# At most two scatters of expert rows in flight on GpSimd, each waiting for the one two in front

## The chip, the cores and the metric

The kernel runs on one core of one Trainium2 chip, in a single launch. The metric is the device time in microseconds (us). The engines of the core are named TensorE (PE in the profile, with PEld for its weight loads), VectorE (DVE), ScalarE (ACT), GpSimd (POOL) and SyncE (SP). SyncE, ScalarE and GpSimd also issue DMAs; those of GpSimd here are indirect ones, which gather or scatter 128 rows by a list of indices.

## What is computed

Two layers over a graph of 3125 nodes with 256 features and 50000 edges: graph attention, a mixture of experts, a graph convolution, and attention over slices. The change lies in the mixture of experts:

```
logits = flat @ router_w.T
probs = softmax(logits, axis=-1)
topk_probs, topk_idx = top_k(probs, TOP_K)              # TOP_K = 2 of 8 experts
topk_probs = topk_probs / (sum(topk_probs) + 1e-09)
h = silu(einsum('nc,ehc->neh', flat, w1)) * einsum('nc,ehc->neh', flat, w3)
y = einsum('neh,ech->nec', h, w2)
out = einsum('ne,nec->nc', gates, y)                    # x = x + out
```

## The kernel before

The program is a chain of phases, each a block in which every engine has its own instruction list, ordered by semaphores written out by hand. `experts_phase` (line 1756) comes after the router and before the graph convolution (`sum_phase`).

The router has sorted the 2 x 3125 chosen pairs of node and expert by expert, and cut them into NI = 56 items of 128 rows, each with rows of one expert alone; unused rows of an item have an index out of bounds and are skipped. In `experts_phase`:

- GpSimd gathers the rows of each item from the table `xn_tab` in HBM (`gather_x`, line 1742), one indirect DMA for an item. Up to 4 are in flight, since gather i waits for gather i - 4 on one of 4 semaphores. Between them and behind them it splits the weights of one expert after the other into a high and a low part (`split`, line 1747), each as soon as TensorE has done with the slot that they go to.
- TensorE, ScalarE and VectorE run through the 56 items in a software pipeline (`item`, lines 1907, 1961 and 2015): transpose x, multiply by w1 and w3 (`go_up`, line 1868 in the profile), silu and gate, transpose h (line 1878), multiply by w2 (`go_down`, line 1889).
- ScalarE copies the result of item i from PSUM over the x rows of that item (`keep_y`, line 1948) and counts up `y_kept`.
- GpSimd, behind its last split, scatters the rows of item i to the table `y_tab` in HBM (line 1833), one indirect DMA for an item, as soon as `y_kept` says that the item is there. All 56 count up one semaphore, `y_out`, by 16 each.
- SyncE and ScalarE wait until all 56 have landed (lines 1808 and 1975). Then they load `y_tab` back in node order (lines 141 and 142), VectorE adds the two gated rows of each node to the residual (line 2032), and the normalized rows of the next layer are stored.

So the order on GpSimd's list is: gathers and the first split, six more splits, then the 56 scatters.

Of the kernel before, what the change touches and what calls it, by code (L numbers as in the profile page):

```python
# [26 lines left out]
N, C, E = 3125, 256, 50000  # L27
# [36 lines left out]
class Kernel:  # L64
# [10 lines left out]
    def sem(self, name):  # L75
        s = self.nc.semaphore(name)
        if self.opened is None:
            return self.ctx.enter_context(s)
        self.opened.append(self.layer.enter_context(s))
        return self.opened[-1]  # L80
# [57 lines left out]
def move(eng, out, in_, landed):  # L138

    eng.dma_start(out[0:MOST], in_[0:MOST]).then_inc(landed, 16)
    eng.dma_start(out[MOST:P], in_[MOST:P]).then_inc(landed, 16)
# [350 lines left out]
def norm_roots(k, act, deviations, roots, tiles=slice(0, NT), turn=1):  # L493
    act.wait_ge(deviations, turn)
    k.nc.scalar.activation(k.rstd[:, tiles], k.rstd[:, tiles], ACT.Sqrt).then_inc(roots, 1)
# [5 lines left out]
NI = (2 * N + NE * (M - 1)) // M  # L501
# [1240 lines left out]
def gather_x(k, pool, i):  # L1742
    pool.indirect_dma_start(out=k.x_row(i), out_offset=None, in_=k.xn_tab,
                            in_offset=bass.IndirectOffsetOnAxis(ap=k.slot_token[:, i:i + 1], axis=0)).then_inc(k.x_in[i % XAHEAD], 16)

def split(k, pool, r):

    raw, high, low = k.staged[:, :], k.weights[:, r % WSLOTS, 0:TCOLS], k.weights[:, r % WSLOTS, TCOLS:2 * TCOLS]  # L1750
    pool.wait_ge(k.staged_in, 16 * r + 16)
    k.steps["pool"](pool, k.nc.gpsimd.tensor_copy(high, raw))  # L1752
    k.nc.gpsimd.tensor_tensor(low, raw, high, ALU.subtract).then_inc(k.w_split, 1)

def experts_phase(k):
# [6 lines left out]
    with ctx:  # L1763
# [7 lines left out]
        ht = [[sb(f"ht{part}{a}", [128, 3, M], F32R) for part in ("high", "low")] for a in range(2)]  # L1771
        x_in = k.x_in
        slot_free = sem("slot_free")
        y_out = k.gather_sem("e_y_out")
        x_turned, x_high, x_kept = (sem(n) for n in ("x_turned", "x_high", "x_kept"))
        up, silued, h_made, h_turned, h_high, h_kept = (sem(n) for n in ("up", "silued", "h_made", "h_turned", "h_high", "h_kept"))
        down, y_kept = sem("down"), sem("y_kept")
# [19 lines left out]
        @block.sync  # L1797
        def _(sp):
            sp.wait_ge(first_low, 3)
            sp.sem_inc(k.w_split, 1)  # L1800
            for r in range(1, NE):
                sp.wait_ge(k.w_split, r)
                e = sp.value_load(k.load_expert[0:1, r:r + 1], min_val=0, max_val=NE - 1)
                sp.dma_start(k.staged[:, :], k.w_tab[bass.ds(e, 1), :, :].rearrange("a p w -> (a p) w")).then_inc(k.staged_in, 16)
                if r >= WSLOTS:
                    sp.wait_ge(down, sp.value_load(k.load_after[0:1, r - WSLOTS:r - WSLOTS + 1], min_val=1, max_val=2 * NI + 2))
                    sp.sem_inc(slot_free, 1)  # L1807
            sp.wait_ge(y_out, 16 * NI)
            for g in range(GROUPS):
                move(sp, ys[:, 0, g * TB:(g + 1) * TB, :], y_rows[:, 0, g * TB:(g + 1) * TB, :], ys_in[g])  # L1810
            table = k.xn_tab.rearrange("(t p) c -> p t c", p=P)
            for g in range(GROUPS):
                last = (g + 1) * TB
                sp.wait_ge(by_act, min(last, 3 * TB + 4))
                if last > 3 * TB + 4:
                    sp.wait_ge(by_dve, last - 3 * TB - 4)
                move(sp, table[:, g * TB:last, :], xn[:, g * TB:last, :], out_done)
            sp.wait_ge(out_done, 32 * GROUPS)

        @block.gpsimd  # L1820
        def _(pool):
            for i in range(XHEAD, NI):
                if i >= X:
                    pool.wait_ge(x_in[i % X], 16 * (i // X))
                gather_x(k, pool, i)
                if i == 15:
                    split(k, pool, 1)
            for r in range(WSLOTS, NE):
                pool.wait_ge(slot_free, r - WSLOTS + 1)
                split(k, pool, r)  # L1830
            for i in range(NI):
                pool.wait_ge(y_kept, i + 3)
                pool.indirect_dma_start(out=k.y_tab, out_offset=bass.IndirectOffsetOnAxis(ap=k.slot_row[:, i:i + 1], axis=0),  # L1833
                                        in_=k.x_row(i), in_offset=None, bounds_check=2 * N - 1, oob_is_err=False).then_inc(y_out, 16)

        def steps(start, item, finish):

            start()
            for i in range(1, NI):  # L1840
                item(i)
            finish()
# [83 lines left out]
        @block.scalar  # L1926
        def _(act):
            act.sem_inc(y_kept, 2)

            def keep_x(i, s):  # L1930
                act.wait_ge(x_turned, i + 1)
                act.wait_ge(up, 2 * i)
                nc.scalar.copy(xt[s][0][:, :, :].rearrange("p a m -> p (a m)"), TURN[:, 0:2 * M]).then_inc(x_high, 1)

            def silu(n, a):
                act.wait_ge(up, n + 3)
                act.wait_ge(h_made, n + 1)
                nc.scalar.activation(gated[a][:, 0:HH[a]], UP[a][:, 0:HH[a]], ACT.Silu).then_inc(silued, 1)  # L1938

            def keep_h(n, a):  # L1940
                act.wait_ge(h_turned, n + 3)
                act.wait_ge(down, n + 1)
                nc.scalar.copy(ht[a][0][:, 0:2, :].rearrange("p b m -> p (b m)"), TH[:, 0:2 * M])
                nc.scalar.copy(ht[a][0][0:TAIL[a], 2, :], TH[0:TAIL[a], 2 * M:3 * M]).then_inc(h_high, 1)

            def keep_y(i, s):
                act.wait_ge(down, 2 * i + 4)
                nc.scalar.copy(k.x_row(i), DOWN[s][:, 0:C]).then_inc(y_kept, 1)  # L1948

            def start():  # L1950
                act.wait_ge(k.staged_in, 16)
                for raw, high, low in firsts:
                    nc.scalar.copy(high, raw).then_inc(first_high, 1)
                act.wait_ge(x_turned, 1)
                nc.scalar.copy(xt[0][0][:, :, :].rearrange("p a m -> p (a m)"), TURN[:, 0:2 * M]).then_inc(x_high, 1)
                silu(0, 0)
                silu(1, 1)
                keep_x(1, 1)
                keep_h(0, 0)

            def item(i):
                silu(2 * i, 0)
                keep_h(2 * i - 1, 1)
                silu(2 * i + 1, 1)
                if i < NI - 1:
                    keep_x(i + 1, (i + 1) % 2)
                keep_h(2 * i, 0)
                keep_y(i - 1, (i - 1) % 2)

            def finish():  # L1970
                keep_h(2 * NI - 1, 1)
                keep_y(NI - 1, 1)

            steps(start, item, finish)
            act.wait_ge(y_out, 16 * NI)
            for g in range(GROUPS):
                move(act, ys[:, 1, g * TB:(g + 1) * TB, :], y_rows[:, 1, g * TB:(g + 1) * TB, :], ys_in[g])
            for half in range(2):
                norm_roots(k, act, deviations, roots, slice(*HALVES[half]), half + 1)
                act.wait_ge(scaled, half + 1)  # L1980
                for t in range(*BY_ACT[half]):
                    nc.scalar.activation(xn[:, t, :], k.res[:, t, :], ACT.Identity, bias=shift[:, t:t + 1], scale=k.rstd[:, t:t + 1]).then_inc(by_act, 1)
# [425 lines left out]
def build(nc, out, **arrays):  # L2408
    ctx = ExitStack()
    with ctx:  # L2410
# [20 lines left out]
        with ExitStack() as ffn:  # L2431
            k.weights = k.sb("weights", [128, WSLOTS, 2 * TCOLS], F32R, ffn)
            k.staged = k.sb("staged", [128, TCOLS], F32, ffn)
            k.staged_in, k.w_split = k.sem("staged_in"), k.sem("w_split")
            k.x_head = k.sb("x_head", [M, XHEAD, C], F32, ffn)
            k.x_row = lambda i: k.x_head[:, i, :]
            k.x_in = [k.gather_sem(f"x_in{s}") for s in range(XAHEAD)]
            router_phase(k)
            experts_phase(k)
# [36 lines left out]
```

## Time and profile before

| | us |
|---|---|
| median of 3 runs | 2350.78 (2350.32 to 2355.63) |
| the profiled execution | 2338.2 |
| its span, from the first to the last instruction | 2336.5 |
| mean granted TensorE clock, share of full speed | 0.746 |
| TensorE matmuls busy | 1364.2 (58%) |
| GpSimd busy | 1107.1 (47%) |
| VectorE busy | 875.7 (37%) |
| the 56 scatters on GpSimd, busy and idle before them | 54.6 and 87.9 |

The share of busy time is an average over phases with different limits, so it says little on a change in one phase. The expert phase lies between about 940 and 1500 us of the span. Instructions are named by their line in the kernel, and by the tile that they write and those that they read.

### The profile page before, as it was taken

To read this page: it belongs to the slowest core of one execution; us is meant where nothing else is said; L and a number is where in the kernel's file an instruction comes from. 1 tells how busy PE (TensorE), PEld (TensorE's weight loads), DVE (VectorE), ACT (ScalarE), POOL (GpSimd) and SP (SyncE) were. 2 spreads that over 40 slices of the span, in tenths; PEclk is the share of its full clock that TensorE was granted. 3 is DMA by queue.
4 is the path that set the end of the run, shared out by engine and by line. 5 is a ranking of instruction groups with operands and counts; after the bars stand their busy time and mean duration, and the time that the engine had idled before them with its cause. 6 is when DMAs were issued, how large, how long until landed. Compare 5 with 4: busy or idle time off the path is not lost. (4 is left out here: it accounts for less than half of the span.)

```text
span 2336.5 us, 22834 instructions
## 1 busy us (share of the span) xinstructions
PE 1364.2 (58%) x6532; PEld 1126.1 (48%) x6532; DVE 875.7 (37%) x1746; ACT 574.4 (25%) x1256; POOL 1107.1 (47%) x1087
## 2 busy tenths in 40 slices
PE   2424555554556166649999667032645354667988
PEld 1313434343345145639999557021434242456867
DVE  6433323333334477403333122700222222235863
ACT  1122332332334013213333122210212121232320
POOL 4276756666661500563222731176666656631530
PEclk7755777776778565769999779565767676778999
DMA  5384867776786503331211111732233323310002
GB/s 130 94 218 121 278 196 241 244 257 210 237 267 207 149 9 91 124 80 39 76 39 39 57 41 48 193 105 86 84 92 87 90 83 87 95 50 1 0 1 55
DMA packets 156898, 268.78 MB, mean 115 GB/s; under 512 B 26654, under 2 KB 119871, under 8 KB 155663
## 3 DMA queue, kind: packets, MB, share of 16 engines
q1 hardware_dynamic: 97027, 132.55, 18.0%
q0 software_dynamic: 46320, 124.26, 17.9%
q10 hardware_dynamic: 13438, 10.56, 2.0%
q8 instruction: 59, 0.97, 0.2%
q14 instruction: 54, 0.44, 0.1%
HBM read 170.08 MB, written 98.14 MB: 115 GB/s over the span
## 5 line engine op out<-in xcount | busy, mean ns | idle before, releaser
L1193 PE MATMUL bank<-sum_held,sum_hot 128*125 128x256 f32 x992 | 288.0, 449 | 370.2 <-issue 217.8
L1175 POOL DMA_INDIRECT sum_rows<-xn_tab,src_e x392 | 372.4, 950 | 256.3 <-issue 115.2
L790 POOL DMA_INDIRECT gat_rows<-xh_tab,src_e x364 | 348.0, 956 | 186.2 <-issue 104.2
L1193 PEld LDWEIGHTS bank<-sum_held,sum_hot 128*125 128x125 f32 x992 | 218.1, 225 | 437.5 <-issue 349.1
L863 PE MATMUL bank<-gat_rows,gat_same 128*128 128x264 f32 x784 | 269.9, 488 | 206.3 <-issue 122.8
L863 PEld LDWEIGHTS bank<-gat_rows,gat_same 128*128 128x128 f32 x784 | 174.9, 244 | 255.7 <-issue 200.0
L1868 PE MATMUL bank<-weights,e_xthigh 128*128 x896 | 226.6, 335 | 62.4 <-issue 57.0
L1203 ACT COPY sum_held<-sum_rows 128x1024 f32 x124 | 125.8, 1043 | 485.2 <-DMA dst_pad<-dstq 361.1
L1223 DVE TENSOR_TENSOR sums<-sums,bank 125x256 f32 x124 | 52.1, 420 | 432.2 <-DMA dst_pad<-dstq 310.2
L907 ACT COPY gat_outs<-bank 128x528 f32<-128x528 f32 x196 | 116.3, 599 | 338.0 <-PE bank L863 209.4
L1868 PEld LDWEIGHTS bank<-weights,e_xthigh 128*128 128x128 f32 x896 | 158.4, 197 | 71.2 <-issue 71.2
L1998 DVE TENSOR_TENSOR e_h<-e_gated,bank 128x342 f32<-128x342 f32 x112 | 57.1, 509 | 339.4 <-ACT e_gated L1938 326.1
L1868 PE MATMUL bank<-weights,e_xtlow 128*128 x448 | 147.1, 328 | 13.7 <-issue 13.7
L1889 PE MATMUL bank<-weights,e_hthigh 128*128 (+2 forms) x672 | 135.5, 297 | 0.3 <-DVE e_htlow L2003 0.3
L816 DVE TENSOR_TENSOR_SCAN bank<-gat_masks,bank 112x128 f32<-112x128 f32 x28 | 12.0, 428 | 315.8 <-remote 217.9
L1938 ACT ACTIVATE e_gated<-bank 128x342 f32<-128x342 f32 x112 | 51.0, 456 | 267.3 <-PE bank L1868 224.8
L1752 POOL CAST weights<-staged 128x4264 fp32r<-128x4264 f32 x7 | 26.3, 3756 | 190.5 <-SPq L1807 190.5
L827 DVE TENSOR_TENSOR gat_rows<-gat_rows,bank 128x1792 f32<-128x1792 f32 x56 | 110.3, 2009 | 0.8 <-ACT bank L899 0.8
L1889 PEld LDWEIGHTS bank<-weights,e_hthigh 128*128 128x128 f32 (+2 forms) x672 | 104.2, 192 | 0.5 <-issue 0.5
L1868 PEld LDWEIGHTS bank<-weights,e_xtlow 128*128 128x128 f32 x448 | 88.1, 197 | 18.7 <-issue 18.7
L1889 PE MATMUL bank<-weights,e_htlow 128*128 x336 | 95.1, 283 | 1.9 <-issue 1.9
L1833 POOL DMA_INDIRECT y_tab<-e_x,slot_row x52 | 50.6, 972 | 86.8 <-ACT e_x L1948 74.6
(497 smaller groups left out, 2396.8 us busy)
## 6 DMA issues: line engine op xcount, KB each, us to landing
parts<-gat_outs SPq DMA_DIRECT2D x27, 1904.0 KB
staged<-w_tab SPq DMA_DIRECT2D x8, 2132.0 KB
w_tab<-w_stage SPq DMA_DIRECT2D x16, 682.0 KB
w_raw<-in_L_ffn_w_dram SPq DMA_DIRECT2D x16, 640.0 KB
gat_rows<-xh_tab,src_e POOLq DMA_INDIRECT x392
sum_rows<-xn_tab,src_e POOLq DMA_INDIRECT x392
w_tab<-w_stage SPq DMA_DIRECT2D x8, 768.0 KB
w_raw<-in_L_ffn_w_dram SPq DMA_DIRECT2D x8, 682.0 KB
```

The source lines that it names most:

```text
L790: pool.indirect_dma_start(out=rows[b % R][:, t, :], out_offset=None, in_=k.xh_tab, in_offset=bass.IndirectOffsetOnAxis(ap=k.src_e[:, b * S ...
L827: v.tensor_tensor(f, f, weight[b % 2][:, t0 * H:t1 * H].rearrange("p (t h a) -> p t h a", h=H, a=1).to_broadcast([EP, SB // 2, H, D]), ALU ...
L863: m = nc.tensor.matmul(k.pairs[duo % DUOS][:, t % 2, 0:sums_w], same[b % 2][:, t, :], rows[b % R][:, t, 0:sums_w], start=True, stop=True)
L907: nc.scalar.copy(outs[b % 2][:, t:t + 2, 0:sums_w], k.pairs[duo % DUOS][:, :, 0:sums_w]).then_inc(taken, 1)
L1175: pool.indirect_dma_start(out=rows[:, at // IP % (RING * GPAIRS), at % IP, :], out_offset=None, in_=k.xn_tab, in_offset=bass.IndirectOffse ...
L1193: m = nc.tensor.matmul(k.ps[s][0:P, 0:C], hot[g % 2][:, s, c, :], held[:, s, c, :], start=(c == 0), stop=(c == IP - 1))
L1203: nc.scalar.copy(held_pair(n), pair).then_inc(staged, 1)
L1223: v.tensor_tensor(into, into, k.ps[s][0:P, 0:C], ALU.add).then_inc(added, 1)
L1868: last = nc.tensor.matmul(bank[:, 0:HH[a]], xt[s][px][:, c, :], part(slot, up_at(m, pw, c) + HB[a], 128, HH[a]), start=(n == 0), stop=(n = ...
L1889: m = nc.tensor.matmul(DOWN[s][:, 0:C], ht[a][ph][0:rows, b, :], part(slot, down_at(pw, 3 * a + b), rows, C), start=(a == 0 and n == 0), s ...
L1938: nc.scalar.activation(gated[a][:, 0:HH[a]], UP[a][:, 0:HH[a]], ACT.Silu).then_inc(silued, 1)
L1998: v.tensor_tensor(h[a][:, 0:HH[a]], gated[a][:, 0:HH[a]], GATE[a][:, 0:HH[a]], ALU.mult).then_inc(h_made, 1)
```

## The change

One semaphore for all scatters becomes two that are used in turn. From the third scatter on, GpSimd waits before each until the scatter two in front has landed: scatter i counts up `y_out[i % 2]`, and scatter i - 2 is the (i // 2)th on that semaphore. Those who wait for all scatters wait for both semaphores, one after the other, 28 scatters on each.

```diff
-        y_out = k.gather_sem("e_y_out")
+        y_out = [k.gather_sem(f"e_y_out{s}") for s in range(2)]
 ...
         @block.sync
-            sp.wait_ge(y_out, 16 * NI)
+            for half in range(2):
+                sp.wait_ge(y_out[half], 16 * (NI // 2))
 ...
         @block.gpsimd
             for i in range(NI):
                 pool.wait_ge(y_kept, i + 3)
+                if i > 1:
+                    pool.wait_ge(y_out[i % 2], 16 * (i // 2))
                 pool.indirect_dma_start(out=k.y_tab, out_offset=bass.IndirectOffsetOnAxis(ap=k.slot_row[:, i:i + 1], axis=0),
-                                        in_=k.x_row(i), in_offset=None, bounds_check=2 * N - 1, oob_is_err=False).then_inc(y_out, 16)
+                                        in_=k.x_row(i), in_offset=None, bounds_check=2 * N - 1, oob_is_err=False).then_inc(y_out[i % 2], 16)
 ...
         @block.scalar
-            act.wait_ge(y_out, 16 * NI)
+            for half in range(2):
+                act.wait_ge(y_out[half], 16 * (NI // 2))
```

## Rows read from the trace of the kernel before

**Rows 1.** The page: TensorE's busy tenths in 40 slices of the span.
```profile
PE   2424555554556166649999667032645354667988
```

**Rows 2.** Timeline of GpSimd: start, duration, line, tiles, count, idle before and releaser.
```profile
1306.99 1.03 POOL L1833 DMA_INDIRECT y_tab<-x_head,slot_row  x1 [0.16 <-issue]
...
1336.46 0.97 POOL L1833 DMA_INDIRECT y_tab<-e_x,slot_row  x1 [0.30 <-issue]
...
1362.01 0.97 POOL L1833 DMA_INDIRECT y_tab<-e_x,slot_row  x1 [0.31 <-issue]
1374.53 0.97 POOL L1833 DMA_INDIRECT y_tab<-e_x,slot_row  x1 [11.55 <-ACT e_x L1948]
...
1444.77 0.97 POOL L1833 DMA_INDIRECT y_tab<-e_x,slot_row  x1 [5.79 <-ACT e_x L1948]
1448.31 0.97 POOL L1833 DMA_INDIRECT y_tab<-e_x,slot_row  x1 [2.56 <-ACT e_x L1948]
```

**Rows 3.** Timeline of ScalarE, the copies of finished items (line 1948) alone.
```profile
1307.59 0.37 ACT L1948 COPY e_x<-bank 128x256 f32<-128x256 f32 x1 [0.47 <-PE bank L1889]
1354.85 0.37 ACT L1948 COPY e_x<-bank 128x256 f32<-128x256 f32 x1 [23.27 <-remote]
...
1380.81 0.37 ACT L1948 COPY e_x<-bank 128x256 f32<-128x256 f32 x1 [0.46 <-PE bank L1889]
...
1436.86 0.37 ACT L1948 COPY e_x<-bank 128x256 f32<-128x256 f32 x1 [0.46 <-PE bank L1889]
1443.63 0.37 ACT L1948 COPY e_x<-bank 128x256 f32<-128x256 f32 x1 [0.51 <-PE bank L1889]
1447.16 0.37 ACT L1948 COPY e_x<-bank 128x256 f32<-128x256 f32 x1 [2.16 <-PE bank L1889]
```

**Rows 4.** Windows: stretch, its length, busy us (instructions) of each engine, clock, DMA.
```profile
474.10:494.20 20.10, 12.74 (x43) 8.92 (x43) 7.04 (x9) 6.08 (x15) 13.41 (x15) 0.67 0.79 262
1280.00:1306.00 26.00, 26.00 (x188) 25.38 (x187) 8.26 (x24) 8.12 (x28) 12.29 (x2) 1.00 0.01 2
1307.00:1314.40 7.40, 7.40 (x55) 7.14 (x53) 1.86 (x6) 1.37 (x5) 5.88 (x6) 1.00 0.25 89
1314.40:1363.00 48.60, 10.34 (x36) 8.13 (x35) 1.55 (x4) 1.73 (x5) 37.00 (x39) 0.56 0.26 92
1363.00:1367.00 4.00, 1.14 (x3) 0.55 (x3) 0.00 (x0) 0.00 (x0) 0.00 (x0) 0.50 0.09 33
1367.00:1374.50 7.50, 4.52 (x19) 3.98 (x19) 2.41 (x7) 2.40 (x8) 0.00 (x0) 0.50 0.00 0
...
1000.30:1042.50 42.20, 10.06 (x35) 8.07 (x35) 1.55 (x4) 1.73 (x5) 27.89 (x30) 0.57 0.38 96
```

**Rows 5.** Timeline of TensorE in the burst, one matmul of many.
```profile
1337.34 0.45 PE L1868 MATMUL bank<-weights,e_xthigh 128*128 x1 [1.73 <-issue]
```

**Rows 6.** Timeline behind the last scatter: SyncE's first load of y_tab.
```profile
1450.41 0.40 SPq L141 DMA_DIRECT2D weights<-y_tab  x1
```

**Rows 7.** Windows, as rows 4, of tenths of a us; the last two columns are DMA.
```profile
1338.50:1338.60 0.10, 0.00 (x0) 0.00 (x0) 0.00 (x0) 0.00 (x0) 0.10 (x1) 0.50 0.01 0
1338.60:1339.10 0.50, 0.00 (x0) 0.29 (x1) 0.00 (x0) 0.00 (x0) 0.20 (x2) 0.50 0.00 0
...
1450.00:1450.10 0.10, 0.00 (x0) 0.00 (x0) 0.00 (x0) 0.00 (x0) 0.00 (x0) 0.50 0.04 1
```

**Rows 8.** DMA queues from 1307 to 1363 us: packets, MB, share of 16 engines.
```profile
q0 software_dynamic: 2064, 5.10, 26.1%
q8 instruction: 1, 0.02, 0.1%
```

**Rows 9.** Timeline of GpSimd in the edge stage, first gathers of two groups of 14.
```profile
474.14 0.95 POOL L790 DMA_INDIRECT gat_rows<-xh_tab,src_e  x1 [2.32 <-remote]
...
494.17 0.95 POOL L790 DMA_INDIRECT gat_rows<-xh_tab,src_e  x1 [2.70 <-remote]
```

**Rows 10.** Line 1329 on GpSimd's sequencer: count, min/median/max ns, first and last start.
```profile
L1329 POOLq EVENT_SEMAPHORE_RANGE_CLEAR  x73: 2/38/850, 794.8 to 813.9; - x73
```

## The prediction

> **What bounds the kernel now.** I read from the whole to the place. In the page's 40 slices of 58.4 us, TensorE is busy to 9 tenths or more in slices 19 to 22, in the expert stage, and falls to 6 in the 23rd and 24th (1285 to 1402 us) [rows 1]. The timeline of GpSimd shows what else happens there: the scatters of expert rows can't begin before the last weight split is done, so the first starts at 1306.99 us; 44 of them then leave without a break until 1362.01 us, (1362.01 - 1306.99) / 43 = 1.28 us apart, each 0.97 us of work and a gap of 0.30 us that waits for nothing; from 1374.53 us on each of the last 12 waits for ScalarE's copy of its item [rows 2]. Those copies show the damage: undisturbed they come every (1436.86 - 1380.81) / 8 = 7.01 us, but after the one at 1307.59 us the next comes at 1354.85 us [rows 3]. The windows give TensorE's part: 188 matmuls in 26 us (7.23 per us) before the burst, still 55 in its first 7.4 us, then 36 in 48.6 us, and only 3 in the 4 us after the burst [rows 4]. In that stretch most matmuls come one at a time, as the one at 1337.34 us, and what they waited for is "issue", no semaphore and no data [rows 5]. So while GpSimd issues indirect DMAs without a pause, the other engines hardly issue at all, with a delay of some 7 us at the start. The same shows behind the gathers of x at 1000 us [rows 4], where the change does nothing.
>
> What it costs: from the copy at 1307.59 us to the last at 1447.16 us lie 13 items. At the undisturbed pace these are 11 x 7.01 and the last two's 6.77 and 3.53 [rows 3], together 87.4 us; they took 139.6, so **52 us** are lost. All of it is on the path: SyncE issues the loads of y_tab 2.10 us after the last scatter starts [rows 6], and nothing after them can begin earlier. In the burst TensorE did (55 + 36 + 3) / 7.23 = 13.0 us of the 87.4, so 74.4 were left at about 1363 us, and the remaining 9.8 us until 1447.16 are the recovery (TensorE slow until 1367 us, then at a granted clock of 0.50, which is 1.2 GHz, until 1374.5 us) [rows 4].
>
> **The change, part by part.** It removes nothing: the same 56 scatters move the same rows. It adds 54 waits on GpSimd, one wait each on SyncE and ScalarE, and one semaphore.
>
> The added waits of SyncE and ScalarE: the first asks for scatter 54, which started 3.5 us before scatter 55 [rows 2], the second for scatter 55, as today. One more satisfied wait lies in front of a wait of 2.10 us, so it is hidden by that; if it were not, it would cost less than the 0.30 us that a whole issue step of GpSimd takes [rows 2]. I take 0.
>
> The added waits of GpSimd, in the tail: for each of the last 12 the one two in front started at least 10 us before [rows 2], so only the instruction itself counts, once, at the last scatter: 0 to 0.30 us. I take 0. What is queued behind each such wait on GpSimd is only the next scatter, and nobody waits for a single scatter, only for all; the x rows are written again only after the loads of y_tab.
>
> The added waits in the burst are where it decides. When does the scatter two in front land? The scatter that starts at 1336.46 us has its last packets between 1338.5 and 1338.6 us, then its DMA engines are empty until the next one's: 2.04 to 2.14 us [rows 2, 7]. The last scatter's packets end before 1450.1 us and SyncE starts at 1450.41 us [rows 6, 7], so a waiter is released at most 0.4 us later. That makes 2.1 to 2.5 us from start to release. Today scatter i starts 2 x 1.28 = 2.56 us after scatter i - 2. **So even now there are hardly more than two in flight**; the bursts don't pile up in the DMA engines, whose packets take 26.1% of their time [rows 8]. From the release to the start of the next scatter GpSimd needs no less than its gap of 0.30 us, and no more than the 0.78 us that it took at the end, where ScalarE's copy ended at 1447.16 + 0.37 = 1447.53 us and the scatter started at 1448.31 us [rows 2, 3]. Two scatters then take 2.4 to 3.28 us: a period between today's 1.28 us (the wait is never felt) and 1.64 us. The trace has no such pair of waits on GpSimd; I take the middle, **1.45 us**, since the wait falls due (2.1 to 2.5 us) just when the engine comes free (1.28 + 0.97 = 2.25 us), and will block in some scatters and not in others.
>
> The Trainium skill, DMA: Bandwidth & Descriptors, section on the anatomy of one DMA on the gpsimd path, puts the time of such a DMA at about 2.0 us plus its bytes over 436 GB/s. An estimate by that is 2.3 us for 128 rows of 1 KB, and two in flight then allow one scatter every 1.15 us: the limit would never be felt and the sum would be 0. The trace's 2.1 to 2.5 us agrees.
>
> What a longer period gives TensorE: today it keeps 36 / 48.6 / 7.23 = 0.10 of its pace at one DMA per 1.28 us. The nearest row with a slower flow is the edge stage, where 14 gathers and a pause make 20.03 us (1.43 us per gather on average) [rows 9] and TensorE issued 43 matmuls in 20.1 us, 0.30 of the pace [rows 4]. A line through both, over the number of DMAs per us, is f = 0.10 + 2.38 x (0.783 - 1/T). It is an estimate: the edge stage may have wanted no more. For T = 1.45 us f is 0.32. The burst lasts until the scatters have caught up with the items: x / 1.45 = 43 + (7.4 + 0.32 (x - 7.4)) / 7.01, so x = 68 us instead of 56. TensorE does 7.4 + 0.32 x 60.5 = 26.8 us in it, 60.6 are left, and with the same recovery the last copy comes at 1307 + 68 + 9.8 + 60.6 = 1445.4 us, some 2 us earlier than today. At T = 1.28 us it is 0, at T = 1.64 us (f = 0.51, x = 81) some 7 us earlier. **The gain of a thinner flow is almost eaten by the longer time that it flows.** Sum: -2 us, bounds 0 and -7. The profiled execution took 2338.2 us (span 2336.5); the median of the runs, 2350.8, lies 12.6 us above, and I carry the difference over: 2348.5.
>
> **The rivals.** A: *starved all the same, and longer* (the slower side). If f doesn't rise with the period but stays 0.10 until the flow really pauses, each us that the burst is stretched is lost. T = 1.34 us gives x = 60 and +4 us, 1.45 gives 65 and +9, 1.64 gives 74 and +17; above 1.41 us it is slower by more than a measurement tells. For it: TensorE is back only 4 us after the burst ended [rows 4]. Against it: in the edge stage pauses of 2.3 and 2.7 us were enough for the engines to go on [rows 4, 9].
>
> B: *GpSimd's added waits are themselves stretched.* In the join stage 73 clears of semaphores, a 38 ns instruction of the same sequencer, were spread over 19.1 us beside its gathers, 0.26 us each, the longest 0.85 us [rows 10]. With 0.26 us on top of 1.64, T is 1.9 us, f = 0.71, x = 102 and the end 16 us earlier; with 0.85 the scatters themselves last until 1307 + 55 x 2.3 = 1433.5 us, 15 us earlier. Against it: the register move in front of each scatter shows no such stretch, since the gap stays 0.30 us all through the burst [rows 2].
>
> C: *the stall goes altogether*, since two in flight no longer shut out what the engines need. Then the 13 items end at 1307.6 + 87.4 = 1395.0 us and the last scatter starts near 1396 us (T up to 1.62 us allows that): -52 us. Against it: two in flight is nearly what there is, and the transfers don't fill the engines. What would have to be shut out is instruction fetch: only one packet of instructions came in the 56 us [rows 8]. Here the engine goes on, if at a tenth of its pace, all through [rows 4, 5], which doesn't look like it.
>
> D: *nothing happens*: the wait is always met in time, T stays 1.28 us, 0 us.
>
> **How the numbers follow.** A measurement of this kernel can't tell 0.3%, 7 us, from no change. Forecast 0.47 (0.44 within 7 us, 0.03 faster), A 0.20 (0.05 within, 0.15 slower), B 0.18 and C 0.10 (faster), D 0.05 (within). Faster 0.31, same 0.54, slower 0.15. The range reaches from B (-16, with some room for its price, 2328) to A at 1.5 us (+12, 2363); outside are C and the tails of A and B, together under 0.2. The likeliest case alone is 2343 to 2351.
>
> **What would show it.** Right: scatters in the burst 1.3 to 1.6 us apart, some gaps longer than 0.30 us and put down to a DMA; the burst ends near 1375 us; matmuls per us in it between 1 and 3.5; the loads of y_tab start between 1443 and 1451 us. A: the same gaps but still about 0.7 matmuls per us, loads after 1454 us. B: scatters 1.9 us apart or more. C: copies of items every 7 us right through. D: rows 2 again. I am wrong if the time of one release is not some 0.3 to 0.8 us, or if the starvation hangs on something else than the rate of GpSimd's DMAs.

## The result and the profile after

Before 2348.52 us (median of 10 runs), after **2305.44 us** (9 runs): the ratio is 0.9815, 95% interval 0.9791 to 0.9838. That is 43 us or 1.9% faster, where 2 us were forecast and the range ended at 2328 us; the interval excludes no change, and leaves open whether it is 2%. The profiled execution took 2289.93 us, 48 us less than that of before.

The scatters on GpSimd, one stretch of the timeline and its end (columns as [rows 2]):
```profile
1336.91 0.97 POOL L1836 DMA_INDIRECT y_tab<-e_x,slot_row  x1 [0.98 <-ACT e_x L1951]
1338.18 0.97 POOL L1836 DMA_INDIRECT y_tab<-e_x,slot_row  x1 [0.30 <-issue]
1340.14 0.97 POOL L1836 DMA_INDIRECT y_tab<-e_x,slot_row  x1 [0.98 <-DMA y_tab<-e_x,slot_row]
1341.42 0.97 POOL L1836 DMA_INDIRECT y_tab<-e_x,slot_row  x1 [0.31 <-issue]
...
1401.41 0.98 POOL L1836 DMA_INDIRECT y_tab<-e_x,slot_row  x1 [0.30 <-issue]
```
The waits bind in every second scatter: a gap of 0.3 us, then one of 0.98. (The first row names ScalarE's latest copy as what ended its gap, but the item of that scatter had been copied before 1308 us, so it is a landing there too.) A pair takes 1341.42 - 1338.18 = 3.24 us, and with some longer gaps the 56 scatters run from 1307.45 to 1401.41 us, 1.71 us apart on average.

The copies of finished items on ScalarE, which answer to [rows 3]:
```profile
1308.02 0.37 ACT L1951 COPY e_x<-bank 128x256 f32<-128x256 f32 x1 [0.47 <-PE bank L1892]
1315.01 0.37 ACT L1951 COPY e_x<-bank 128x256 f32<-128x256 f32 x1 [0.46 <-PE bank L1892]
...
1391.85 0.37 ACT L1951 COPY e_x<-bank 128x256 f32<-128x256 f32 x1 [0.52 <-issue]
1395.39 0.37 ACT L1951 COPY e_x<-bank 128x256 f32<-128x256 f32 x1 [2.17 <-PE bank L1892]
```
And the windows, as [rows 4]:
```profile
1307.00:1314.40 7.40, 7.40 (x56) 7.21 (x55) 2.82 (x9) 2.81 (x11) 4.71 (x6) 1.00 0.20 71
1314.40:1363.00 48.60, 48.60 (x348) 47.19 (x348) 16.38 (x49) 16.34 (x55) 27.52 (x29) 1.00 0.20 69
```
Where 36 matmuls ran in 48.6 us there are now 348, at the full clock. The stall is gone, not thinned: from the copy at 1308.02 to the last one the 13 items take 87.4 us, exactly the undisturbed sum of the prediction. SyncE's first load of y_tab, as [rows 6], moved from 1450.41 us to here:
```profile
1403.58 0.40 SPq L141 DMA_DIRECT2D weights<-y_tab  x1
```
That is 46.8 us earlier, and 8 us after the last copy instead of 3: the end is now bound by the scatters, which are 6 us behind the items. The other stall, behind the gathers of x [rows 4], is untouched: copies at 994.61 and 1040.50 us.

### The profile page after: what moved, and what is told of

It reads as the page before. It is cut to its first block and busy times, and to the rows that moved or that the text cites. A ratio compares the mean times of both kernels' runs of the same rounds, so it can differ in the third digit from the quotient of the medians.

```text
span 2288.2 us, 22890 instructions
## 1 busy us (share of the span) xinstructions
PE 1354.8 (59%) x6532; PEld 1120.9 (49%) x6532; DVE 875.1 (38%) x1746; ACT 575.4 (25%) x1256; POOL 1109.4 (48%) x1087
## 5 line engine op out<-in xcount | busy, mean ns | idle before, releaser
L585 PE MATMUL bank<-ident,w_raw 128*128 128x128 f32 (+3 forms) x288 | 66.0, 348 | 25.8 <-ACT w_stage L594 14.5
```

The source lines that it names most:

```text
L585: t = self.k.nc.tensor.transpose(bank[0:rows, at:at + w], x, self.k.ident[0:x.shape[0], 0:x.shape[0]])
```

## The experiments

Stages ahead of the experts differ by up to 25 us between executions (the first gather of x starts between 934 and 959 us). Runs of one execution are therefore compared by the **stage**: from the start of the first gather of x to the start of the last scatter, read from the timeline of GpSimd. The stage still holds the stall behind the gathers of x, which also differs between executions: in the runs that change neither the gathers nor the order, 363 to 371 us pass from the first gather to the first scatter (365 before, 371 in e1, e4 and e15). The column "scatters", from the start of the first scatter to that of the last, is free of that. "Share" is TensorE's matmuls per us in the dense scatters, over the 7.23 of [rows 4].

| run | scatters apart, us | share | scatters, us | stage, us | stage against before |
|---|---|---|---|---|---|
| before | 1.28 | 0.10 | 141.3 | 506.0 |  |
| after, two in flight | 1.28 and 1.95, mean 1.71 | 0.99 | 94.0 | 457.9 | -48.1 |
| e1, three in flight | mostly 1.28 | 0.13 | 141.5 | 512.5 | +6.5 |
| e6, one in flight | 3.24 | 0.99 | 179.0 | 541.7 | +35.7 |
| e5, short clear | 1.27 | 0.11 | 140.9 | 504.8 | -1.2 |
| e9, clear of 128 columns | 1.36 | 0.13 | 140.2 | 503.1 | -2.9 |
| e10, of 256 | 1.47 | 0.57 | 120.3 | 483.7 | -22.3 |
| e15, of 384 | 1.57 | 0.99 | 88.7 | 459.3 | -46.7 |
| e3, clear of 16, waited for | 1.87 | 0.99 | 103.5 | 467.7 | -38.3 |
| e2, of 256, waited for | 2.08 | 0.99 | 114.5 | 479.1 | -26.9 |
| e4, a drain every 14 | 1.28, then 3.2 to 4.0 | see there | 131.6 | 502.2 | -3.8 |
| e14, half of the rows | 1.28 | 0.11 | 142.0 | 505.5 | -0.5 |
| e7, spread, no limit | 1.28 in sevens | see there |  | 488.6 | -17.4 |
| e8, spread, two in flight | 1.3 to 2.8, some 3.8 to 7.6 |  |  | 452.5 | -53.5 |
| e11, gathers limited too | as after |  | 95.0 | 443.1 | -62.9 |
| e12, e8 and e11 together | as e8 |  |  | 434.5 | -71.5 |
| e13, e12 and an earlier split | as e8 |  |  | 415.8 | -90.2 |

**Is it the wait, or what the wait does to the rate?** e1 keeps semaphores and waits, but lets three be in flight:
```diff
-        y_out = [k.gather_sem(f"e_y_out{s}") for s in range(2)]
+        y_out = [k.gather_sem(f"e_y_out{s}") for s in range(3)]
...
-                if i > 1:
-                    pool.wait_ge(y_out[i % 2], 16 * (i // 2))
+                if i > 2:
+                    pool.wait_ge(y_out[i % 3], 16 * (i // 3))
```

> The limit is raised from two scatters in flight to three, with three semaphores in turn. R (the rate is what counts: at one scatter per 1.28 us the other engines are starved, at one per 1.6 us not): the third scatter in front started 3.84 us ago, and a landing with the step to the next start costs some 3.25 us in the trace of the changed kernel, so no wait is ever felt, scatters are 1.28 us apart again, TensorE stalls as in the kernel before, and the profiled execution takes about 2338 us. W (a wait for a landing, on GpSimd and whatever it costs, is what lets the other engines in): some 2290 us as with two in flight, the copies of items every 7 us.

The stall is back. The copies:
```profile
1325.46 0.37 ACT L1951 COPY e_x<-bank 128x256 f32<-128x256 f32 x1 [0.47 <-PE bank L1892]
1356.47 0.37 ACT L1951 COPY e_x<-bank 128x256 f32<-128x256 f32 x1 [15.82 <-remote]
1388.78 0.40 ACT L1951 COPY e_x<-bank 128x256 f32<-128x256 f32 x1
```
Two items took 63 us, and the scatters as long as before (141.5 us; the stage is 6.5 us longer through its gathers). Seven of the scatters start 1.7 to 2.7 us behind the one in front, one of them put down to a landing and the others to "issue" (e5 has such gaps too, without any wait); this was not enough. A wait as such frees nothing (W falls).

e2 and e3 have no limit at all, only something for GpSimd to do in between:
```diff
                 pool.wait_ge(y_kept, i + 3)
+                k.steps["pool"](pool, nc.gpsimd.memset(pace[:, :], 0.0))
```

> The kernel before, with no limit and one semaphore; instead GpSimd clears a 128 x 256 scratch tile in front of every scatter and waits for that, some 0.3 to 0.6 us, so that scatters are 1.6 to 1.9 us apart. R (rate): no stall, the copies of items every 7 us, about 2290 us (up to 2303 if the scatters are 1.9 us apart and so end later than the items). W (only a wait for a landing helps): the stall stays and lasts longer, 56 items' scatters in 1.6 us each: 2338 us or more, up to 2355.

> As the run with the long clear, but a 128 x 16 tile, so that scatters are 1.4 to 1.5 us apart: the period of my forecast. R as a line (my prediction's f): TensorE keeps about 0.32 of its pace, last copy 2 us earlier than before, 2336 us. R with a threshold below 1.45 us: no stall, about 2290 us. R with a threshold above it (between 1.5 and 1.6 us): the full stall and longer, 2347 us (rival A).

Waiting for the clear cost more than I reckoned, so the periods are 2.08 and 1.87 us and e3 missed the stretch it was meant for. But both say the same: no stall, copies 7 us apart right through, without any wait for a landing. In e3, for 75 us:
```profile
1325.00:1400.00 75.00, 75.00 (x536) 72.80 (x535) 25.42 (x74) 25.59 (x85) 43.85 (x80) 1.00 0.18 63
```
Both lose some of it again, because the last scatter then starts 16 and 28 us after the last copy.

**At which rate?** e5, e9, e10 and e15 clear a tile of 2, 128, 256 and 384 columns without waiting for it (two tiles in turn in the last three, with a wait on the clear two in front, always met):
```diff
+                if i > 1:
+                    pool.wait_ge(paced, i - 1)
+                nc.gpsimd.memset(pace[:, i % 2, :], 0.0).then_inc(paced, 1)
```

> The kernel before, with no limit; in front of every scatter GpSimd clears two columns of a scratch tile and doesn't wait for that, so that scatters should be evenly 1.35 to 1.55 us apart, the stretch between the 1.28 us that starves TensorE and the 1.62 us (alternating) and 1.87 us (even) that don't. L (my prediction's line): f between 0.2 and 0.4, copies of items some 20 us apart. Q (something downstream takes each scatter's descriptors at a fixed price between 1.28 and 1.62 us; a queue fills when they come faster, and engines are blocked when it is full): either no stall at all, if the period is above that price, copies 7 us apart; or a stall whose onset is later than the 7 us of before (10 to 20 us), if it is below.

> The kernel before, no limit; in front of every scatter GpSimd clears a 128 x 128 tile (two in turn) without waiting for it. The clear of two columns took 0.12 us and lay within the gap of 0.31 us (period still 1.28 us, stall as before); one of 256 columns took 0.33 us. With 0.19 us behind the clear as there, the even period is 0.97 + 0.22 + 0.19 = 1.38 us. L (my prediction's line): f = 0.24, copies of items some 29 us apart in the burst. Q (fixed price per scatter between 1.28 and 1.62 us, a queue that fills): a full stall if the price is above 1.38 us, with an onset up to some 10 us later than the kernel before shows; none at all if it is below.

> The same with a 128 x 256 tile: 0.97 + 0.33 + 0.19 = 1.49 us, evenly. L: f = 0.36, copies some 19 us apart. Q: no stall if the price lies between 1.38 and 1.49 us, or below; a stall with a late onset if it is between 1.49 and 1.62 us.

> The kernel before, no limit, with the clear of a 128 x 384 tile in front of every scatter, not waited for: an even period of 0.97 + 0.43 + 0.18 = 1.58 us (at 1.46 us TensorE kept 7.0 / 12.2 = 0.57 of its pace, at 1.36 us 7.0 / 43 = 0.16 once the stall had set in). If the mean period decides: a line through those two gives 1.03 at 1.58 us, so copies 7 to 8 us apart, hardly a stall. If the landing wait's alternating gaps (0.3 and 0.97 us) are what helps: copies still 9 to 11 us apart.

e5 tells nothing on the question: its clear of 0.12 us fits into the gap of 0.30, and the period stayed 1.27 but for five starts. The windows of e9, e10 and e15 in turn, behind the onset:
```profile
1336.00:1382.00 46.00, 10.77 (x42) 8.60 (x41) 1.13 (x3) 1.36 (x4) 40.19 (x67) 0.54 0.25 88
```
```profile
1325.00:1386.00 61.00, 43.73 (x250) 41.58 (x250) 12.12 (x33) 12.02 (x36) 54.16 (x83) 0.83 0.24 82
```
```profile
1329.00:1400.00 71.00, 71.00 (x507) 68.97 (x506) 24.48 (x72) 24.38 (x81) 63.59 (x91) 1.00 0.22 76
```
42, 250 and 507 matmuls: 0.91, 4.1 and 7.1 per us. **Between 1.36 and 1.57 us per DMA TensorE goes from an eighth of its pace to all of it.** The share holds what the clock does as well: the granted clock, 1.00 in e15, is 0.54 on average in e9's stretch and 0.83 in e10's. An even 1.57 us does what the alternating gaps do, so it is the period and not the alternation. Nor is it idle time of GpSimd: with its clears it was busy for 63.59 of the 71 us in e15. Counted by the scatters alone, e15 ends 5 us sooner than the changed kernel (one execution each), since its scatters keep up with the items. The onset doesn't move with it; e9 from its first scatter on:
```profile
1322.20:1329.60 7.40, 7.34 (x53) 6.95 (x52) 1.67 (x6) 1.25 (x4) 6.57 (x11) 1.00 0.25 88
1329.60:1333.00 3.40, 0.00 (x0) 0.00 (x0) 0.81 (x2) 0.83 (x2) 3.05 (x6) 0.86 0.14 48
```
53 matmuls in 7.4 us, as the 55 of [rows 4], and then none for a while. At 1.47 us there is a steady half pace. Q, a queue that fills later when the flow is slower and then blocks everything, is not what is seen.

e4 waits for a full landing before every 14th scatter only:
```diff
                 pool.wait_ge(y_kept, i + 3)
+                if i and i % 14 == 0:
+                    pool.wait_ge(y_out, 16 * i)
```

> The kernel before; GpSimd waits only in front of every 14th scatter, until all in front of it have landed: 13 steps of 1.28 us and a pause of some 2.3 us after it, 1.42 us per scatter on average, the pattern of the gathers in the edge stage. R on the mean rate: as the run with scatters 1.4 to 1.5 us apart. P (what helps is a pause in which nothing flows; without one the stall sets in after some 7 us): TensorE runs for about 7 us after each pause and stalls for the 10 us behind, 0.4 of its pace over the groups: some 2325 to 2335 us.

Its second group, the 7 us behind the pause and then the rest:
```profile
1344.00:1351.00 7.00, 6.31 (x40) 6.01 (x39) 1.37 (x4) 1.81 (x5) 4.94 (x6) 0.83 0.21 75
1351.00:1362.00 11.00, 6.54 (x30) 5.97 (x31) 1.31 (x4) 0.91 (x3) 8.56 (x9) 0.84 0.26 91
```
5.7 matmuls per us, then 2.7: the pattern that P describes. The next group was worse from its start (15 in the 7 us from 1364.4 us), so a pause of 2.3 us doesn't restore the full 7 us. The copies come 19 to 26 us apart and the scatters take 9.7 us less than before (the stage, with its longer stall at the gathers, only 3.8). Over the groups a scatter takes 1.44 us on average and TensorE keeps 102 / 52.9 / 7.23 = 0.27 of its pace (1331.3 to 1384.2 us), between e9 and e10; whether a pause does more than lower the mean rate is not settled by this.

**Bytes, or the number of DMAs?** e14 scatters as often, but only rows for the first of each token's two experts (the output lacks the second experts' part, and the loads behind read the first half twice):
```diff
-    ... bounds_check=2 * N - 1, oob_is_err=False).then_inc(y_out, 16)
+    ... bounds_check=N - 1, oob_is_err=False).then_inc(y_out, 16)
```

> The kernel before with as many scatters, but the bound on their row numbers is halved, so that rows for the second of a token's two experts aren't written; the loads at the end take the first half of the table twice. About half of the packets and bytes for the same number of DMAs. If bytes or packets shut TensorE out: with half of them per scatter at 1.28 us the flow is below that of the 1.87 us pacing, no stall, copies of items 7 us apart, about 45 us faster than the kernel before. If the number of DMAs that GpSimd issues does: the full stall, copies 47 and 18 us apart, same time as before.

The queue of the scatters from 1317 to 1371 us, and the copies; [rows 8] has 2064 packets, 5.10 MB and 26.1% in 56 us:
```profile
q0 software_dynamic: 1968, 2.48, 13.9%
```
```profile
1317.67 0.37 ACT L1948 COPY e_x<-bank 128x256 f32<-128x256 f32 x1 [0.47 <-PE bank L1889]
1373.02 0.37 ACT L1948 COPY e_x<-bank 128x256 f32<-128x256 f32 x1 [23.98 <-issue]
```
Half of the bytes and of the DMA engines' time, and the full stall: 55 us without a copy. Bytes are not what shuts TensorE out. The packets were not halved, contrary to what I expected, so packets and DMAs are not told apart.

**The other side.** e6 is the changed kernel with one semaphore and one in flight:

> One in flight: each scatter waits for the one in front of it. With the price of a landing and the next start in the changed kernel (1.28 + 1.95 us for a pair, so 3.23 us from one start to the start that its landing allows) scatters are 3.2 us apart, the last at 1307 + 55 x 3.2 = 1483 us, 82 us after that of two in flight, while the items end at about 1395 us as there: the scatters become the bound, and the execution takes some 80 us more than the changed kernel, 30 more than the kernel before. If the release were as cheap as my lower bound (2.4 us), the last would start at 1439 us, 38 us after that of two in flight.

```profile
1440.26 0.97 POOL L1836 DMA_INDIRECT y_tab<-e_x,slot_row  x1 [2.25 <-DMA y_tab<-e_x,slot_row]
1443.49 0.97 POOL L1836 DMA_INDIRECT y_tab<-e_x,slot_row  x1 [2.25 <-DMA y_tab<-e_x,slot_row]
...
1494.42 0.97 POOL L1836 DMA_INDIRECT y_tab<-e_x,slot_row  x1 [1.93 <-DMA y_tab<-e_x,slot_row]
```
3.24 us from a start to the start that its landing allows; the items end at 1403.27 us, the scatters 91 us later, and the stage is 83.8 us longer than with two. This is the price of a stricter limit.

**What is left to gain.** e7 and e8 put seven scatters behind each weight split, as soon as their items are done, e7 in the kernel before, e8 in the changed one:
```diff
             for r in range(WSLOTS, NE):
                 pool.wait_ge(slot_free, r - WSLOTS + 1)
                 split(k, pool, r)
+                if r < NE - 1:
+                    for i in range(7 * (r - WSLOTS), 7 * (r - WSLOTS + 1)):
+                        scatter(i)
-            for i in range(NI):
+            for i in range(7 * (NE - WSLOTS - 1), NI):
```

> The kernel before, no limit, but seven scatters behind each weight split from the first on, when their items are done, instead of 42 behind the last split: six bursts of seven, 9 us each. If the other engines stall as soon as a burst runs, 6 x 9 x 0.9 = 48 us are lost and nothing is gained. If the stall sets in only after some 7 us (before, and the run with a drain), at most 2 us of each burst are lost: 40 to 52 us faster than before, and the last scatter starts about 1 us after the last copy, not 6 us as in the changed kernel.

> The same spread order with the changed kernel's limit of two in flight. No stall, and no backlog of scatters at the end: 4 to 6 us faster than the changed kernel, since the last scatter starts 1 us after the last copy instead of 6. Against the spread order without a limit it should be the same to 10 us faster, by what those short bursts still lose.

One burst of e7 runs from 1168.00 to 1176.7 us. Its windows:
```profile
1168.00:1176.00 8.00, 7.50 (x55) 7.10 (x53) 1.81 (x6) 1.32 (x5) 6.17 (x7) 1.00 0.82 294
1176.00:1185.00 9.00, 5.40 (x27) 5.33 (x28) 2.50 (x7) 2.41 (x8) 0.72 (x1) 0.81 0.19 75
```
The onset is late, as expected, but the stall goes on behind the burst: 27 matmuls in the next 9 us instead of 65. Copies come 10.55 and 9.14 us apart, 5.7 us lost per burst where I allowed 2, so 17 us are gained and not 40. With the limit (e8) nothing is lost: the items stay 7 us apart. There the third scatter of most sevens starts 5.6 to 7.6 us after the second, as landings are late while the next weights are loaded (DMA share 0.96 from 1109.6 to 1115.2 us). The loads of y_tab start 3.3 us after the last copy instead of 8, with a stage 5.4 us shorter than the changed kernel's, as expected.

e11 limits the gathers of x to two in flight as well (XAHEAD from 4 to 2, and the same wait in front of the third and fourth); e12 joins e8 and e11.

> The changed kernel, and the gathers of x are limited to two in flight in the same way (two semaphores in turn instead of four). If what starves TensorE behind them is their rate too, one per 1.25 us, the stall after 994 us goes: 46 us from one copy of an item to the next become about 7, some 35 to 40 us faster than the changed kernel; 0.37 us more for each of 56 gathers make GpSimd up to 20 us later at the next weight split, which has some 45 us until its weights are used, so that costs nothing. If gathers starve for another reason (they read rows of x from DRAM, the scatters write), no change.

> Both limits and the spread order of the scatters together: the 35 to 40 us of the gathers and the 5 us of the spread order beside the changed kernel, some 40 to 45 us faster than it and 80 to 90 us (3.5 to 3.8%) faster than the kernel before. If the scatters behind the first split meet the late end of the gathers and delay the second split, some us less.

e11: 0.9722 of the time of before, interval 0.9658 to 0.9786; e12: 0.9644, 0.9580 to 0.9708. The gathers' stall goes (first line, e11: 370 matmuls in 52 us, the stretch that held 35 in 42 us), but a new wait stands behind it (second line), and the list of TensorE's waits names it (second fence):
```profile
995.00:1047.00 52.00, 51.88 (x370) 50.31 (x369) 17.44 (x52) 17.26 (x58) 27.39 (x29) 1.00 0.33 107
1051.00:1076.00 25.00, 1.03 (x7) 0.83 (x6) 0.78 (x3) 0.45 (x2) 19.51 (x10) 0.59 0.17 44
```
```profile
PE bank L1873 <- POOL weights L1755: 24.0, 1, 24.0
```
So e11's stage is 15 us shorter than the changed kernel's, where 35 to 40 were expected, and e12's is 23 us shorter, where 40 to 45 were. The gathers end at 1062 us, and the second weight split, queued behind them on GpSimd, is 24 us too late. I had held that it has 45 us to spare; the items, now undisturbed, ask for it at 1051 us. e13 takes that split into the middle of e12's gathers:
```diff
+                if i == 33:
+                    pool.wait_ge(slot_free, 1)
+                    split(k, pool, 2)
```

> The version with both limits and the spread order, and the second weight split is moved from behind the last gather to the middle of the gathers (in front of the 35th), right when its slot comes free. If the 25 us in which TensorE waits for that split (1042 to 1068 us there) are what the limited gathers cost, they go: about 25 us faster than the version without the move, some 110 us faster than the kernel before. If the gathers that are now later (13 us of split, and the rest at 1.6 us) come too late for their items, or the next wait takes its place, 5 to 15 us only.

The stage is 18.7 us shorter than e12's, of some 25 expected: that wait is gone, and some items in the later gathers take 1.2 to 1.8 us more. **0.9599** of before, interval 0.9527 to 0.9671. The whole times of e12 and e13 (2263.7 and 2263.0 us, not measured side by side) overlap, so the 18.7 us rest on one execution each. Both beat the kernel before; the changed kernel, at 0.9815, was measured against it at another time. The order by sevens fits this routing, with seven items to an expert in this stretch; for another it would have to follow the items.

## Why the prediction was wrong

Right: the burst starves TensorE's issue, all of it on the path, 52 us at stake; an undisturbed stretch of 87.4 us; no cost of the added waits on SyncE and ScalarE (the loads start 2.17 us after the last scatter, 2.10 before), and none on GpSimd where a scatter waits for its item anyway, as the end of e8 shows (the last scatter starts 1.14 us after the last copy, 1.15 before).

**The step that failed is f(T)**, TensorE's share at a longer period: "a line through both", from 0.10 at 1.28 us and 0.30 at the edge stage's 1.43 us, and with it the sentence that the gain of a thinner flow is almost eaten by the longer time that it flows. Measured, f is 0.10 at 1.28, 0.13 at 1.36, 0.57 at 1.47 and 0.99 at 1.57 us; the line gave 0.21, 0.34 and 0.45 for the last three. The second point of the line was not a measure of what GpSimd's DMAs leave to TensorE. The 20.1 us of that row, taken in two:
```profile
474.10:478.48 4.38, 0.00 (x1) 0.03 (x1) 4.38 (x6) 1.11 (x5) 3.43 (x4) 0.50 0.69 232
478.48:494.20 15.72, 12.74 (x43) 8.88 (x43) 2.66 (x4) 4.97 (x10) 9.98 (x12) 0.72 0.82 270
```
```profile
478.48 2.10 PE L863 MATMUL bank<-gat_rows,gat_same 128*128 128x264 f32 x4 [5.46 <-DVE gat_rows L827]
```
For the first 4.4 us TensorE waited for VectorE; then it was busy for 12.74 of 15.7 us beside the gathers. Its matmuls there took 0.30 us of busy time each, against 0.14 in the experts' undisturbed row, and the clock was lower, so counting them against 7.23 per us read a wait for VectorE and longer matmuls as starvation. I had written that the edge stage may have wanted no more, called the line an estimate, and then let it carry the sum and both of its bounds.

The term next to it was mis-sized, not wrong in kind: from one scatter's start to the start that its landing allows I took 2 x 1.45 = 2.9 us out of 2.4 to 3.28, and it is 3.24 (e6). That it lies inside is luck: the step from the release to the next start, 0.30 to 0.78 us in the sum, is some 1.1 us. In e6 the packets of the scatter of 1440.26 us are over by 1442.4 us, and SyncE goes on 2.11 us after the last scatter, but GpSimd's next one starts at 1443.49 us; the upper bound of the landing, 2.5 us, made up for it. T is then 1.62 us, in my bounds (1.71 with the longer gaps). By the line 1.62 us would still have been 7 us; by the measured f it is the whole stall. At the 1.45 us that I took, by e10, some 21 us would have been gained.

Rival C gave 1395.0 us for the last item (1395.39 measured) and -52 us; it had 0.10. Against it stood "two in flight is nearly what there is". True of the number and the wrong thing to weigh: the path from 1.28 to 1.6 us is short in us and crosses the whole step. What C left out is the 6 us by which the scatters now trail the items: 52 less 5 are the 47 that SyncE's loads show. In A f was to stay 0.10 up to 1.64 us, and in B T was to be 1.9 us and more; neither is seen. (B's second case is added up with 1.45 + 0.85 = 2.3 us; with the 1.64 of its first it is 2.49 us, and 4 us earlier instead of 15.) For instruction fetch nothing was settled: in the changed kernel from 1307 to 1402 us queues 8 and 14 bring 7 and 3 packets where [rows 8] has one, but TensorE also used ten times as many instructions.

The rule of the Trainium skill that I weighed (DMA: Bandwidth & Descriptors, the anatomy of one DMA on the gpsimd path) agrees with the landing (2.3 us by it, 2.1 to 2.5 us in the trace of before); for one scatter every 1.15 us it would also need a start right behind it, and e6 shows 3.24 us for both.

## What to carry to other kernels

A dense run of GpSimd's indirect DMAs can stop TensorE although the DMA engines are a quarter busy; look for matmuls that wait for "issue" beside such a run, and pace it (here at 1.57 us per DMA, 1.28 being too fast), by a limit in flight or by work in between. What lies between "starved" and "free" may be a step: measure the share at two or three rates before drawing a line through points of different stages, and look what the engine waited for in each. And when a stall goes, look on the same queue for what is late next: here the scatters themselves by 6 us, then a weight split by 24.

## What the runs showed of the hardware

TensorE's instructions in the stall come on a raster. In the kernel before, matmuls and weight loads in turn, waiting for nothing but "issue":
```profile
1340.14 0.44 PE L1868 MATMUL bank<-weights,e_xthigh 128*128 x1 [2.35 <-issue]
1341.54 0.29 PEld L1868 LDWEIGHTS bank<-weights,e_xtlow 128*128 128x128 f32 x1 [2.51 <-issue]
1342.94 0.44 PE L1868 MATMUL bank<-weights,e_xtlow 128*128 x1 [2.36 <-issue]
1344.34 0.29 PEld L1868 LDWEIGHTS bank<-weights,e_xthigh 128*128 128x128 f32 x1 [2.51 <-issue]
```
One every 1.40 us, here and there 0.70. And the stall begins after 7.4 us and 53 to 55 matmuls, whether the scatters are 1.28 or 1.36 us apart and whether they carry all of their rows or half (e9, e14), as if TensorE first used up what it has on hand. GpSimd seems to be held up at times too: in e5, which waits for no landing, five scatters in a row between 1345 and 1356 us start 1.4 to 2.8 us behind the one in front, the gaps put down to "issue". What sets the raster, and what is shut out, was not tried; the bytes it is not. The Trainium skill, SBUF — State Buffer, section Who interferes with whom, says that a DMA never contends with a compute engine. Whether data in SBUF are concerned here no run shows; for TensorE's instructions beside a dense run of GpSimd's DMAs the measurement decides: 36 matmuls in 48.6 us at one DMA per 1.28 us, 348 with a limit.
